# Cross-attention and experts in one program, with the first 512 tokens three expert pairs ahead

## The chip, the cores and the metric

One core of a Trainium2 chip runs the whole program. The metric is device time in microseconds (us) of one execution; lower is better. Engines are called by their profile names: PE (matmul; PEld is its weight load), DVE (vector), ACT (scalar), POOL (GpSimd) and SP (the queue that issues DMA).

## What is computed

A decoder layer over 4 batches of 256 tokens, width 256, all in float32:

```python
x = layernorm(x + self_attention(x))            # 32 heads of 64, 8 KV heads, window 128
x = layernorm(x + cross_attention(x, ctx))      # 16 heads of 16, 1601 keys per batch, lengths masked
x = layernorm(x + experts(x))
# experts, per token h:
probs = softmax(h @ router_w.T); comb = top-8 of 64, normalised
for e in 64: g, u = split(h @ wgu[e].T); acc += ((silu(g) * u) @ wd[e].T) * comb[:, e]
acc += sigmoid(h @ shared_gate.T) * shared_mlp(h)
```

## The kernel before

`decoder_layer` runs three programs one after the other: `self_attention`, `cross_attention`, `mixture_of_experts`. Each opens its own block, so every engine leaves one program before it enters the next. Within a program each engine has one queue written out by hand, and semaphores (`wait_ge`, `then_inc`) join them. An engine runs its own queue in order.

**Cross-attention.** A batch has 4 groups of 4 heads (g = 0 to 3), and a group has 13 key tiles. For each tile PE computes scores (L886), ACT takes exponentials in two halves (`exponentials`, L1405), and PE weighs the values into the bank pair `outs` (`weigh_values`, L906). In groups 0 to 2 PE and DVE also find the row maxima of the next group (L853, L1136), so group 3 of the last batch has nothing of that kind. When group 3 is through, a chain closes the batch: copy `outs` (ACT), turn it (`turn_outputs`, L921), divide (`normalize_outputs`, L1167 to L1173), turn again (`turn_attn`, L928), copy (L1429), output projection (`project_out`, L937), residual and statistics (`add_residual`, L1183 to L1192), a root on POOL (L1311), normalisation (L1197), a last turn (`turn_x2`, L945) and the copy into `keep.hT` (L1435), which holds the tokens of all batches, transposed. In batches 0 to 2 this chain lies among the key steps of the next batch; in batch 3 nothing lies beside it.

**Experts.** 64 routed experts and the shared one are 33 pairs (`N_PAIRS`), and the 1024 tokens are two halves c = 0, 1 of 512. A unit is one pair on one half: 66 units, in the order pair 0 half 0, pair 0 half 1, pair 1 half 0, and so on. Float32 products are made of three f32r products of parts (upper and rest), so a unit is 12 matmuls of 512 columns for gate and up (L1592) and 6 for down (L1604), which add into four PSUM banks `y_sum` over all pairs. PE's order is gate and up of unit n, then down of unit n - 2. Between the two lie tanh (ACT L1785), `gated` and `prod` (DVE L1698, L1701), `act_w` = prod times the router's weights (POOL L1749), the upper part (ACT L1797) and the rest (DVE L1689). Once in a pair the next pair's weights are split: upper part by ACT (L1766), rest by DVE (L1642).

Ahead of the units PE computes the router's logits (L1567), DVE and ACT make softmax, top 8 and `comb` (L1651 to L1679), PE turns `comb` (L1577), DVE copies it (L1683), SP stores it to DRAM (L1546) and loads it back, broadcast over partitions, as `mix_w` (L1540), three pairs ahead. After the last unit come `zT` (L1720), turns (L1630), statistics over all 8 token tiles (L1725, L1728), one root on POOL (L1760), normalisation (L1734) and 8 stores.

## Time and profile before

| | us |
|---|---|
| runs (3) | 1346.31, 1351.64, 1352.33; median 1351.64 |
| the profiled execution: its own time | 1352.95 |
| its span, first to last instruction | 1351.1 |
| mean granted TensorE clock | 0.956 |
| PE busy / PEld / DVE / ACT / POOL | 88% / 56% / 69% / 48% / 33% of the span |

The profiled execution's own time is 1.85 us above its span and 1.3 us above the median of the runs. Granted clock 1.00 is 2.4 GHz and 0.50 is 1.2 GHz. Self-attention takes the span up to about 415 us, cross-attention from there to about 1038 us, the experts the rest.

### The profile page before, as it was taken

Reading aid. Unit: us, or ns where it says so; the run is one execution under the profiler, and the core shown is the slowest. Engines: PE = TensorE matmul, PEld = TensorE weight load, DVE = VectorE, ACT = ScalarE, POOL = GpSimd, SP = SyncE. Lnnn points to the kernel's source line nnn. Section 1 sums busy time; section 2 is a strip of 40 time slices with the busy share of each in tenths; the row PEclk is TensorE's granted clock in tenths of the full one; section 3 lists DMA queues with packets and bytes.
Section 4 is the critical chain, followed back from the end, with each engine's and each line's share of the span. In section 5 each row is a group of like instructions: output and inputs, shape, how many; then the busy total and the mean of one; then the engine's idle time right before and its main releaser. Section 6 shows DMA issues by size and latency. Waiting matters only on the chain. (4 is left out here: it accounts for less than half of the span.)

```text
span 1351.1 us, 24842 instructions
## 1 busy us (share of the span) xinstructions
PE 1195.7 (88%) x7948; PEld 760.0 (56%) x7948; DVE 928.0 (69%) x1806; ACT 646.0 (48%) x1537; POOL 443.0 (33%) x590
## 2 busy tenths in 40 slices
PE   6898889889896989986998979988997899999996
PEld 2455455454455744564446634565444688888884
DVE  4756856756746877695876777696862677777775
ACT  1551541541632746683667746684664233333331
POOL 3644544635533700151004400161000134333332
PEclk9899899899998989998999989998997799999998
DMA  8000000000100010001000010000001233223320
GB/s 321 17 1 0 16 0 0 16 0 0 44 0 1 2 50 1 2 2 51 2 2 1 1 52 1 2 1 1 2 1 37 106 109 120 112 109 109 109 97 31
DMA packets 19534, 51.69 MB, mean 38 GB/s; under 512 B 3629, under 2 KB 7597, under 8 KB 19311
## 3 DMA queue, kind: packets, MB, share of 16 engines
q1 hardware_dynamic: 16959, 40.72, 8.7%
q10 hardware_dynamic: 2480, 9.77, 1.9%
q8 instruction: 52, 0.85, 0.3%
q14 instruction: 43, 0.35, 0.1%
HBM read 49.16 MB, written 1.32 MB: 37 GB/s over the span
## 5 line engine op out<-in xcount | busy, mean ns | idle before, releaser
L1405 ACT ACTIVATE probs<-xscore 128x512 f32<-128x512 f32 (+1 forms) x416 | 225.3, 593 | 119.5 <-PE xscore L886 117.3
L1136 DVE TENSOR_REDUCE mx_part<-wide 128x1 f32<-128x448 f32 x352 | 198.0, 617 | 22.1 <-PE wide L853 21.3
L1592 PE MATMUL gate_up<-h_parts,w_parts 128*128 128x512 f32 x792 | 197.9, 400 | 3.8 <-DVE w_parts L1642 3.8
L1592 PEld LDWEIGHTS gate_up<-h_parts,w_parts 128*128 128x128 f32 x792 | 153.0, 194 | 38.7 <-issue 4.0
L1749 POOL TENSOR_TENSOR act_w<-prod,mix_w 128x512 f32<-128x512 f32 x66 | 107.4, 1627 | 189.0 <-DVE prod L1701 162.7
L886 PE MATMUL xscore<-qTx,kTx 128*128 128x256 bf16 (+1 forms) x832 | 137.8, 283 | 24.3 <-DVE qTx L1161 9.0
L906 PE MATMUL outs<-probs,v 128*32 128x256 f32 (+2 forms) x1792 | 143.6, 395 | 0.1
L886 PEld LDWEIGHTS xscore<-qTx,kTx 128*128 128x128 bf16 (+1 forms) x832 | 63.7, 100 | 121.5 <-ACT probs L1405 80.1
L474 POOL TENSOR_TENSOR probs<-probs,rden 128x256 f32<-128x256 f32 (+1 forms) x128 | 101.8, 828 | 86.9 <-DVE rden L403 86.9
L518 ACT ACTIVATE probs<-score,negm 128x128 f32<-128x128 f32 (+1 forms) x256 | 104.2, 421 | 43.1 <-DVE negm L387 43.0
L1785 ACT ACTIVATE th<-gate_up 128x512 f32<-128x512 f32 x66 | 39.6, 599 | 175.0 <-PE gate_up L1592 175.0
L853 PE MATMUL wide<-kTx,qT 128*128 128x448 bf16 (+1 forms) x448 | 108.4, 343 | 2.3 <-ACT v L1395 1.9
L1604 PE MATMUL y_sum<-act_parts,w_parts 128*128 128x512 f32 x396 | 103.7, 397 | 4.5 <-DVE act_parts L1689 2.4
L306 PE MATMUL proj<-shared,xT 128*128 128x512 f32 x192 | 95.0, 627 | 11.7 <-DMA b_qkv<-in_qkv_b 10.0
L410 DVE COPY probsT<-turn 128x768 f32<-128x768 f32 x64 | 60.6, 947 | 60.4 <-PE turn L269 60.0
L458 POOL TENSOR_TENSOR y_sin<-hT,sin 128x256 f32<-128x256 f32 x80 | 88.5, 1130 | 41.2 <-DVE hT L365 41.1
L1698 DVE SCALAR_TENSOR_TENSOR gated<-th,gate_up 128x512 f32<-128x512 f32 x66 | 45.4, 688 | 76.2 <-ACT th L1785 76.2
L1604 PEld LDWEIGHTS y_sum<-act_parts,w_parts 128*128 128x128 f32 x396 | 74.1, 188 | 23.0 <-ACT act_parts L1797 4.1
L387 DVE TENSOR_REDUCE negm<-score 128x2 f32<-128x256 f32 (+1 forms) x128 | 64.7, 549 | 23.0 <-PE score L257 21.8
L753 PE MATMUL wide<-w_kv,ctxT 128*128 128x256 f32 (+1 forms) x272 | 73.6, 396 | 5.9 <-DVEq L1014 5.9
L906 PEld LDWEIGHTS outs<-probs,v 128*32 128x32 f32 (+2 forms) x1792 | 35.4, 108 | 67.3 <-issue 34.7
L784 PE MATMUL wide<-ident_bf,k_stack 128*128 128x128 bf16 (+1 forms) x832 | 56.1, 220 | 19.0 <-POOL k_stack L1293 12.4
(176 smaller groups left out, 1970.4 us busy)
## 6 DMA issues: line engine op xcount, KB each, us to landing
mix_w<-mix_rows SPq DMA_DIRECT2D x33, 512.0 KB, 3.9
weights<-in_pairs SPq DMA_DIRECT2D x33, 384.0 KB, 4.0
ctxT<-in_ctxT SPq DMA_DIRECT2D x3, 1601.0 KB, 7.0
shared<-in_qkv_wT ACTq DMA_DIRECT2D x3, 1024.0 KB, 10.1
w_out<-in_out_wT ACTq DMA_DIRECT2D x1, 2048.0 KB, 19.5
ctxT<-in_ctxT ACTq DMA_DIRECT2D x1, 1601.0 KB, 21.0
b_qkv<-in_qkv_b ACTq DMA_DIRECT2D x3, 512.0 KB, 11.1
xT<-in_xT SPq DMA_DIRECT2D x4, 256.0 KB, 2.7
```

Of the source, the lines that this page charges most:

```text
L306: mm = nc.tensor.matmul(proj[j % 2][:, :], xT[:, k, q * P:(q + 1) * P], w_qkv[:, k, c * CHUNK:(c + 1) * CHUNK], start=(k == 0), stop=(k == ...
L458: op = nc.gpsimd.tensor_tensor(y_sin[:, i % 3, :].rearrange("p (h d) -> p h d", d=DH)[:, :, lo:lo + DH // 2], y[:, i % 3, :].rearrange("p ...
L474: op = nc.gpsimd.tensor_tensor(p, p, rden[:, g % 3, q, two].unsqueeze(2).broadcast_to([P, HEADS_H, hi - lo]), ALU.mult)
L518: op = nc.scalar.activation(probs[:, h % PROB_SLOTS, side, lo:hi], score[:, h % 2, side, lo:hi], ACT.Exp, bias=negm[:, g % 3, q, m:m + 1], ...
L853: nc.tensor.matmul(max_bank(g, i)[:, 0:cols], qT0[:, h, q * P:(q + 1) * P], kT[:, h, lo:lo + cols], start=True, stop=True).then_inc(wide_d ...
L886: mm = nc.tensor.matmul(score[pair][0:n, e * T:(e + 1) * T], kT[:, g * GH + j, t * P:t * P + n], qT[:, g % 2, j, :], start=True, stop=True)
L906: mm = nc.tensor.matmul(outs[32 * j:32 * j + V_COLS, side_, :], v1[0:rows, v_tile, g * GH + j, :], probs[0:rows, (slot + j // 2) % 6, j % ...
L1136: nc.vector.tensor_reduce(mx_part[:, q, e, c - 1:c] if c else mx[:, q, e, 0:1], max_bank(g, i)[:, 0:cols], AX_X, ALU.max).then_inc(mx_read ...
L1405: nc.scalar.activation(probs[0:n, m % 6, :, :].rearrange("p e t -> p (e t)"), score[pair][0:n, :], ACT.Exp).then_inc(exp_done, 1)
L1592: mm = nc.tensor.matmul(gate_up[:, c, s, :], w_parts[:, slot, w, lo:lo + P], h_parts[:, h, k, c * HALF:(c + 1) * HALF], start=(i == 0), st ...
L1604: mm = nc.tensor.matmul(y[:, c, d, :], w_parts[:, slot, w, GU + d * P:GU + (d + 1) * P], act_parts[:, c, a, :], start=(first and i == 0), ...
L1749: nc.gpsimd.tensor_tensor(act_w[:, c, :], prod[:, c, :], mix_w[:, slot, c * HALF:(c + 1) * HALF], ALU.mult)\
```

## The change

The last batch of cross-attention and the experts become one program, `cross_attention_and_experts`. The expert code moves into a class `Experts` whose methods are called from each engine's queue.

- **SBUF and PSUM.** The experts' buffers are laid over those of cross-attention that are dead by then (`Room`), and their banks are those of `wide`, `outs`, `turn` and `score`. `w_parts` has 6 slots instead of 3; `mix_w` is two rings, one per half, of 256 KB per load instead of 512 KB.
- **Order of units.** Units 0, 1, 2 are pairs 0, 1, 2 on half 0. Then pair i + 3 on half 0 alternates with pair i on half 1, 30 times. Units 63, 64, 65 are pairs 30, 31, 32 on half 1.
- **Router in two parts.** Tiles 0 to 5 (batches 0 to 2) have their logits, softmax and top 8 among the steps of the last batch's group 3, tiles 6 and 7 after the batch is closed. Each part has its own store to DRAM and its own loads.
- **Early work.** Weight loads start in the last batch's group 0. ACT places the upper parts of weights 0 to 2 in group 1 and of `hT` of batches 0 to 2 in group 2. DVE splits the rests in group 3.
- **The closing chain.** The gate and up matmuls of units 0 to 2 stand between its PE steps. On ACT tanh of units 1 and 2 stand behind `act_place_act` of unit 0; on POOL `root` stands behind `pool_lead(0)`.
- **Waits.** PE waits between gate and up too (`gated_ready`, then `prod_ready`), where before it waited once ahead of both; tanh is released by `gate_done`.
- **The end.** Half 0 is complete three units before the end; its residual, turns, statistics and root are placed there, and after the last unit only half 1's are left.
- POOL's copy of x2 into `keep.x` and the wait `x2_kept` are gone.

```diff
-        cross_attention(nc, dram, keep)
-        mixture_of_experts(nc, dram, keep, scratch, out)
+        cross_attention_and_experts(nc, dram, keep, scratch, out)
...
+    S_LOGITS, S_COMB = 1, 9
...
+            def last_batch(b):                                   # PE
+                plain_groups(b)
+                g = N_GROUPS - 1
+                scores(b, g, 0)
+                for step in range(K_TILES):
+                    if step + 1 < K_TILES:
+                        scores(b, g, step + 1)
+                    weigh_values(b, g, step)
+                    if step == S_LOGITS:
...
+                        experts.pe_logits(pe, 0)
+                    if step == 3:
+                        turn_outputs(b, g - 1)
+                    if step == S_COMB:
+                        experts.pe_turn_comb(pe, 0)
...
+                experts.pe_gate(gate, 0, 0, (0,))
+                turn_outputs(b, g)
+                experts.pe_gate(gate, 0, 0, (1,))
+                experts.pe_up(up, 0, 0, (0,))
+                turn_attn(b)
+                experts.pe_up(up, 0, 0, (1,))
+                project_out(b)
...
+                experts.pe_gate(gate, 1, 0)
+                pe.wait_ge(experts.prod_ready, 1)
+                experts.pe_up(up, 1, 0)
+                pe.wait_ge(experts.w_rest_done, 3)
+                pe.wait_ge(experts.gated_ready, 2)
+                experts.pe_gate(gate, 2, 0)
+                turn_x2(b)
+                pe.wait_ge(experts.prod_ready, 2)
+                experts.pe_up(up, 2, 0)
...
+                experts.pe_logits(pe, 1)
+                experts.pe_rest(pe)
...
+            def last_batch(b):                                   # DVE
+                plain_groups(b)
+                experts.dve_split_h(dve, 0)
+                experts.dve_split_weights(dve, 0, 0, 0)
+                experts.dve_logits(dve, 0)
+                experts.dve_split_weights(dve, 1, 1, 1)
+                experts.dve_probabilities(dve, 0)
+                normalize_outputs(b, N_GROUPS - 2)
+                experts.dve_choose(dve, 0)
+                experts.dve_split_weights(dve, 2, 2, 2)
+                experts.dve_copy_comb(dve, 0)
+                experts.dve_split_h(dve, 1)
+                normalize_outputs(b, N_GROUPS - 1)
+                experts.dve_unit(dve, 0, early=True)
+                experts.dve_split_weights(dve, 3, 3, 0)
+                add_residual(b)
+                experts.dve_gated(dve, 1, 1, gu_banks[0])
+                normalize_rows(b)
+                experts.dve_prod(dve, 1, 1, gu_banks[0], early=True)
+                experts.dve_split_act(dve, 0, 0, early=True)
+                experts.dve_unit(dve, 2)
+                experts.dve_logits(dve, 1)
+                experts.dve_split_act(dve, 1, 1, early=True)
+                experts.dve_split_h(dve, 2)
+                experts.dve_probabilities(dve, 1)
+                experts.dve_choose(dve, 1)
+                experts.dve_split_act(dve, 2, 0)
+                experts.dve_rest(dve)
...
+            add_out_bias(B - 1)                                  # POOL
+            experts.pool_pad(pool)
+            experts.pool_lead(pool, 0)
+            root(B - 1)
+            experts.pool_lead(pool, 1)
+            experts.pool_lead(pool, 2)
+            experts.pool_rest(pool)
...
+                experts.act_tanh(act, 0, 0, gu_banks[0], early=True)      # ACT, after copy_outputs
+                copy_attn(b)
+                experts.act_place_weights(act, 3, 0, 32)
+                experts.act_place_act(act, 0, 0, early=True)
+                experts.act_tanh(act, 1, 1, gu_banks[0], early=True)
+                experts.act_tanh(act, 2, 0, gu_banks[0])
+                copy_hT(b)
...
+        def main(i, u, it=None):                                 # PE, 30 times: n = 2i + 3
+            pe.wait_ge(self.w_rest_done, pair + 1)
...
+            pe.wait_ge(self.gated_ready, used + 1)
+            self.pe_gate(self.gu_banks[0][0], (u + L) % S, 0)
+            pe.wait_ge(self.prod_ready, used + 1)
+            self.pe_up(self.gu_banks[0][1], (u + L) % S, 0)
+            if first:
+                self.pe_down(pe, 1, 1, 0)
+                pe.wait_ge(self.h_rest_done, 3)
+            else:
+                self.pe_down(pe, n - 2, (u + L - 1) % S, 0, last=False)
+                pe.wait_ge(self.gated_ready, n)
+            self.pe_gate(self.gu_banks[1][0], u % S, 1)
...
+            self.pe_up(self.gu_banks[1][1], u % S, 1)
+            if first:
+                self.pe_turn_comb(pe, 1)
+                self.pe_down(pe, 2, 2, 0)
+            else:
+                self.pe_down(pe, n - 1, (u - 1) % S, 1, first=(it is None and i == 1))
```

## Rows read from the trace of the kernel before

**Rows 1.** Stages (--windows): us, busy of PE, PEld, DVE, ACT, POOL, clock, DMA share, GB/s

```profile
1007.30:1025.20 17.90, 16.79 (x168) 5.98 (x168) 0.98 (x4) 14.59 (x27) 0.00 (x0) 1.00 0.00 1
1025.16:1038.80 13.64, 6.18 (x20) 4.07 (x20) 3.56 (x12) 2.03 (x4) 1.32 (x2) 0.63 0.00 0
1038.80:1068.45 29.65, 21.32 (x76) 17.53 (x77) 16.45 (x45) 7.46 (x13) 2.65 (x4) 0.65 0.33 115
1078.00:1332.00 254.00, 254.00 (x1104) 207.03 (x1103) 179.70 (x213) 90.69 (x153) 100.13 (x62) 1.00 0.29 103
```

**Rows 2.** Timeline (start, us, what, idle before and its releaser), the closing chain

```profile
1023.74 1.42 PE L906 MATMUL outs<-probs,v 128*32 128x256 f32 x16
1025.88 0.66 PE L921 MATMUL xturn<-ident,o_sb 128*128 128x128 f32 x4 [0.72 <-ACT o_sb L1411]
1027.67 0.66 PE L928 MATMUL xturn<-ident,shared 128*128 128x128 f32 x4 [1.14 <-DVE shared L1173]
1029.35 3.75 PE L937 MATMUL outs<-shared 128*128 128x256 f32 x8 [1.02 <-ACT shared L1429]
1033.24 0.76 DVE L1183 TENSOR_TENSOR z<-outs,x_bias 128x256 f32<-128x256 f32 x2 [5.63 <-PE outs L937]
1035.26 0.71 POOL L1311 TENSOR_TENSOR rstd<-var_eps,half_power 128x2 f32<-128x2 f32 x1 [101.72 <-DVE var_eps L1192]
```

**Rows 3.** Timeline, one key tile on ACT in group 2 of the last batch

```profile
998.87 1.09 ACT L1405 ACTIVATE probs<-xscore 128x512 f32<-128x512 f32 x2 [0.60 <-PE xscore L886]
```

**Rows 4.** Groups by line and form, 1038 to 1078 us: busy us, mean ns | idle before

```profile
L1567 PEld LDWEIGHTS y_sum<-w_router,hT 128*128 128x128 f32 x32 | 6.9, 332 | 3.3 <-DMA w_router<-in_router_wT 3.3
L1766 ACT ACTIVATE w_parts<-weights 128x768 fp32r<-128x768 f32 x3 | 2.5, 837 | 2.1 <-DMA weights<-in_pairs 2.1
```

**Rows 5.** Timeline, the router's chain over all 8 token tiles

```profile
1049.44 0.63 ACT L1773 ACTIVATE ex<-logit 128x512 f32<-128x512 f32 x1 [5.62 <-DVE logit L1657]
1055.40 0.69 DVE L1679 SCALAR_TENSOR_TENSOR comb<-chosen,trec 128x512 f32<-128x512 f32 x1
1057.26 1.28 DVE L1683 COPY combT<-y_sum 66x512 f32<-66x512 f32 x2 [1.17 <-PE y_sum L1577]
```

**Rows 6.** The chain that ended last (start, us, what): the router's weights through DRAM

```profile
1058.57 2.92 DMA mix_rows<-combT
1061.51 3.62 DMA mix_w<-mix_rows
```

**Rows 7.** Groups by line, 1078 to 1332 us

```profile
L1749 POOL TENSOR_TENSOR act_w<-prod,mix_w 128x512 f32<-128x512 f32 x62 | 101.5, 1638 | 158.3 <-DVE prod L1701 158.3
L1642 DVE TENSOR_TENSOR w_parts<-weights,w_parts 128x768 fp32r<-128x768 f32 x30 | 61.5, 2050 | 0.0
L1698 DVE SCALAR_TENSOR_TENSOR gated<-th,gate_up 128x512 f32<-128x512 f32 x61 | 42.0, 689 | 71.2 <-ACT th L1785 71.1
```

**Rows 8.** DVE L1642 over the span: ns min/median/max, first and last start

```profile
L1642 DVE TENSOR_TENSOR w_parts<-weights,w_parts x33: 951/2051/2053, 1043.9 to 1321.7; 128x768 fp32r<-128x768 f32 x33
```

**Rows 9.** Stretches of 2 us around the first `down` (--windows, as Rows 1)

```profile
1066.00:1068.00 2.00, 0.38 (x2) 0.00 (x0) 0.76 (x1) 1.32 (x3) 1.76 (x2) 0.96 1.00 338
1070.00:1072.00 2.00, 2.00 (x6) 1.54 (x6) 2.00 (x2) 0.00 (x0) 1.37 (x1) 0.50 0.97 391
```

**Rows 10.** Timeline, the end of the program

```profile
1331.36 1.55 PE L1604 MATMUL y_sum<-act_parts,w_parts 128*128 128x512 f32 x6
1336.94 1.63 PE L1604 MATMUL y_sum<-act_parts,w_parts 128*128 128x512 f32 x6 [0.96 <-DVE act_parts L1689]
1338.61 1.23 DVE L1720 TENSOR_TENSOR zT<-y_sum,hT 128x1024 f32<-128x1024 f32 x1 [0.69 <-PE y_sum L1604]
1339.75 2.74 DVE L1725 BATCH_NORM_STATS2 stats<-gate_up 128x6 f32<-128x256 f32 x8
1343.31 1.65 POOL L1760 TENSOR_TENSOR rstd<-var_eps,half_power 128x8 f32<-128x8 f32 x1 [7.97 <-DVE var_eps L1730]
1344.99 3.71 DVE L1734 TENSOR_SCALAR x<-gate_up,mean_var,rstd 128x256 f32<-128x256 f32 x8 [1.76 <-POOL rstd L1760]
```

More of the change, by code:

```diff
@@ L546, in cross_attention, with cross_attention_and_experts @@
+def cross_attention_and_experts(nc, dram, keep, scratch, out):
     K_TILES = KEY_TILES
@@ L649, in cross_attention @@
         turn = psum("xturn", [P, 512])
+        gu_banks = ((wide[:, 0, :], wide[:, 1, :]), (outs[:, :, :].rearrange("p s t -> p (s t)"), turn))
+        y_banks = ((wide[:, 2, :], wide[:, 3, :]), score)
+        experts = Experts(nc, ctx, dram, keep, scratch, out, (early, heads, queries, values, weighed), (gu_banks, y_banks), half_power)
         turn_bf = turn[:, :].bitcast(BF16)
@@ L969, in batch @@
                         scores(b, g, step + 1)
-                    if joined:
-                        key_step(b + 1, step - DELAY)
+                    key_step(b + 1, step - DELAY)
                     if step < K_TILES:
@@ L1306, in batch, with root @@
                   .then_inc(xb_ready, 1)
-                for step in range(JOINT_STEPS):
-                    if joined:
-                        key_step(b + 1, step - DELAY)
+            def root(b):
                 pool.wait_ge(var_ready, at(b, 1, 1))
                 nc.gpsimd.tensor_tensor(rstd[:, :], var_eps[:, :], half_power[:, 0:QT], ALU.pow).then_inc(ln_rstd, 1)
-                pool.wait_ge(x2_ready, at(b, QT, QT))
-                pool.sem_inc(keep.passed, 1)
-                nc.gpsimd.tensor_copy(keep.x[:, bass.ds(b * QT, QT), :], x2[:, :, :]).then_inc(x2_kept, 1)
+            def batch(b):
+                add_out_bias(b)
+                for step in range(JOINT_STEPS):
+                    key_step(b + 1, step - DELAY)
+                root(b)
             for step in range(KEY_STEPS):
@@ L1411, in copy_outputs, with copy_attn, copy_hT, batch @@
                 nc.scalar.activation(o_sb[:, :, :], outs[:, :, :], ACT.Copy).then_inc(o_copied, 1)
-            def batch(b, joined):
+            def copy_attn(b):
+                act.wait_ge(aturn_done, at(b, 1, 1))
+                for k in range(KT):
+                    nc.scalar.activation(attnT[:, k, :], turn[:, k * T:(k + 1) * T], ACT.Identity,
+                                         bias=v_bias[:, k:k + 1]).then_inc(attnT_copied, 1)
+            def copy_hT(b):
+                act.wait_ge(hturn_done, at(b, 1, 1))
+                nc.scalar.activation(keep.hT[:, :, bass.ds(b * T, T)], turn[:, :].rearrange("p (k t) -> p k t", k=KT),
+                                     ACT.Copy).then_inc(hT_copied, 1)
+            def batch(b):
                 for g in range(N_GROUPS - 1):
@@ L1423, in batch @@
                         copy_outputs(b, N_GROUPS - 1)
-                    if joined:
-                        key_step(b + 1, step - DELAY)
+                    key_step(b + 1, step - DELAY)
                     if step == S_ATTN:
-                        act.wait_ge(aturn_done, at(b, 1, 1))
-                        for k in range(KT):
-                            nc.scalar.activation(attnT[:, k, :], turn[:, k * T:(k + 1) * T], ACT.Identity,
-                                                 bias=v_bias[:, k:k + 1]).then_inc(attnT_copied, 1)
@@ L1431, in batch @@
-                if joined:
-                    for t in range(V_EARLY, K_TILES):
-                        copy_values(b + 1, t)
-                act.wait_ge(hturn_done, at(b, 1, 1))
-                nc.scalar.activation(keep.hT[:, :, bass.ds(b * T, T)], turn[:, :].rearrange("p (k t) -> p k t", k=KT),
-                                     ACT.Copy).then_inc(hT_copied, 1)
+                        copy_attn(b)
+                for t in range(V_EARLY, K_TILES):
+                    copy_values(b + 1, t)
@@ new lines, in batch, with last_batch @@
+                copy_hT(b)
+            def last_batch(b):
+                for g in range(N_GROUPS):
+                    for t in range(K_TILES):
+                        exponentials(b, g, t)
+                        if g == 1 and t == 1:
+                            act.wait_ge(hT_copied, at(b, 1, 0))
+                            experts.act_place_weights(act, 0, 0, 16)
+                        if g == 1 and t in (5, 8):
+                            experts.act_place_weights(act, t // 3, t // 3, 16)
+                        if g == 2 and t in (2, 4):
+                            experts.act_place_h(act, t // 2 - 1)
+                        if g == N_GROUPS - 1 and t == S_LOGITS + 3:
+                            experts.act_router(act, 0)
+                    copy_outputs(b, g)
+                experts.act_tanh(act, 0, 0, gu_banks[0], early=True)
+                copy_attn(b)
+                experts.act_place_weights(act, 3, 0, 32)
+                experts.act_place_act(act, 0, 0, early=True)
+                experts.act_tanh(act, 1, 1, gu_banks[0], early=True)
+                experts.act_tanh(act, 2, 0, gu_banks[0])
+                copy_hT(b)
+                act.wait_ge(hT_copied, at(b, 1, 1))
+                experts.act_place_h(act, 2)
+                experts.act_place_act(act, 1, 1, early=True)
+                experts.act_router(act, 1)
+                experts.act_place_act(act, 2, 0)
+                experts.act_rest(act)
```

856 lines of the change are left out of this document (503 added, 353 removed).

## The prediction

> **What bounds the kernel now.** I read the chain that ended last first: from 1078 us on it is PE's matmuls alone, so the experts' steady stretch is bound by PE. The view by stages gives its rate: PE is busy for all of 254.00 us and does 1104 matmuls, 0.230 us each at full clock [rows 1]. A unit of 18 is 4.14 us: 2.76 for gate and up, 1.38 for down. This is work that the change leaves as it is. The stage view then shows where PE is not full. Between 1025.16 us, the end of the last `weigh_values` (1023.74 + 1.42), and 1038.80 us PE works 6.18 us of 13.64, at a mean clock of 0.63 [rows 1, 2]: each step of the closing chain waits for the one before. From 1038.80 to 1068.45 us PE is busy 21.32 of 29.65 us at clock 0.65 [rows 1], and gets through three units' gate and up and the router, work that at 0.230 us a matmul is 8.3 us and a few us more. The timeline of the router names the waits: softmax and top 8 from 1049.44 to 1056.09 us, the copy of `combT` to 1058.54 [rows 5], then 2.92 us to DRAM and 3.62 us back [rows 6].
>
> From 1025.16 us to the end of the last down at 1338.57 (1336.94 + 1.63) [rows 2, 10] are 313.4 us. 66 units at 4.14 us would be 273.2. So 40.2 us lie there beside the units at full rate; that is what the change can win, and what it must still pay of it is counted below. After the last down stand another 12.5 us to 1351.1.
>
> **Ahead of the new hand-over.** (1) ACT in groups 1 and 2 gets three `act_place_weights` of 0.84 us [rows 4] and two `act_place_h` of 1024 elements, by elements 1.1 us each: 4.7 us. A key tile there has 1.09 us of exponentials and 0.60 idle [rows 3], so an insertion overruns its tile by 0.24 or 0.5 us, in all 1.7 us. PE runs a tile ahead and some of it is absorbed. Bounds 0 and 1.7; I take 0.5. (2) Group 3 is not idle on PE: 16.79 of 17.90 us busy, ACT 14.59 [rows 1], the two in turns. So what PE gets there is added. The logits of six tiles are 24 weight loads; 32 of them took 6.9 us at clock 0.50 [rows 4], 0.216 each, so 0.108 at full clock: 2.6 us. Turning six tiles of `comb` goes by the 0.66 us of four turns [rows 2]: 0.7, more likely than the 1.0 of that proportion, since the ends are modelled. ACT's router work (0.63 us for eight tiles [rows 5], 0.5 for six, and two small ones) is about 0.95 us, of which ACT's idle time hides 0.45: 0.5. In all 3.8. (3) Would `pe_turn_comb(0)` wait at step 9? The eight-tile chain from exponential to `comb` took 6.65 us [rows 5]. Six tiles are about 5.1, and `normalize_outputs` in the middle of it is another 1.1 (from the end of one turn to the start of the next [rows 2]). Counted by tiles of 17.90 / 13 = 1.38 us [rows 1] and the 2.6 us of logits, ACT reaches its router about 9.5 us into group 3, so `comb` is ready at +15.7; PE comes to the end of step 9 at about +17. No wait, with 1.3 us to spare. DVE has 16.9 us idle in group 3 before [rows 1], enough for the roughly 12 us placed there. So PE's end of group 3, called S, is 1025.16 + 0.5 + 3.8 = 1029.5.
>
> **The hand-over, from S.** The parts of unit 0's gate and up (0.69 us each) fill the waits of 0.72 and 1.14 us around the turns [rows 2]; turns end at S+1.5 and S+3.5, up ends at S+4.2, ACT's copy at S+4.5. `project_out` took 3.75 us, most of it at clock 0.50 (the stage's mean is 0.63) [rows 1, 2]; at full clock, now that PE has been busy, 1.8: S+6.3. Unit 1's gate and up: S+9.1.
>
> Here the first stall comes. `tanh` of unit 1 stands behind `act_place_act(0)`, that behind POOL's unit 0, that behind `prod(0)` (S+4.9) and `mix_w`. The store is issued when `combT` is copied, 2.3 us before S; 2.9 us and about 3 us later (half the bytes of a 3.62 us load) [rows 6] it is S+3.6: in time. POOL takes 1.64 us [rows 7], to S+6.6, so ACT is not late. But DVE's `split_weights(3)` starts at S+5.4 beside POOL. This split takes 951 ns alone and 2050 beside POOL's multiplication [rows 7, 8]; so it ends at S+7.5, `add_residual` takes 2.0 (1033.24 to 1035.26 [rows 2]) and `gated(1)` 0.69 [rows 7]: S+10.2. PE's gate of unit 2 waits 1.1 us. The Trainium skill (SBUF — State Buffer, Who interferes with whom) has it that a DVE instruction with two SBUF inputs and a GpSimd one that reads SBUF exclude each other for a whole instruction; by it each `split_act` that falls just behind POOL's start could lose 1.6 us where the row says 1.1, about 1 us more in all.
>
> Then gate(2), `turn_x2`, up(2) (S+13.7), logits of two tiles 0.9, down(0) (S+15.9), unit 3's gate and up (S+18.7), down(1) (S+20.1), unit 4 (S+22.9), turn of `comb` 0.2, down(2) (S+24.5). DVE keeps up: behind `prod(2)` (S+14.5) it does two tiles of router, three splits, one held by POOL, and is at `gated(3)` by S+20.4. The second store waits for that turn: `combT` is copied at S+23.6, so `mix_w` of half 1 lands at S+29.5, POOL's unit 4 ends at S+31.3, its split, behind POOL's unit 5, at S+33.6. PE wants down(4) at S+31.6: a wait of 2.0 us, and down(4) ends at S+35.0. A pause of that size before the first down (PE busy 0.38 of 2.00 us) was followed by a stretch at clock 0.50, six matmuls in 2 us instead of 8.7 [rows 9]; for that I add 0.7, bounds 0 and 4. So S+35.7 = 1065.2. In it are 7 gates and ups and 5 downs, 26.2 us; the other 9.5 are the 4.8 of the closing chain's and router's PE work and 4.7 of waits and clock.
>
> **Steady and end.** 59 units (gate and up 7 to 65, down 5 to 63) at 4.14 are 244.3. The added wait between gate and up: there is a boundary between up and down already, and the rate shows nothing for it (18 x 0.230 is the whole period). Bounds 0 and 0.03 us a unit, that is 2 us; I take 0.5. Per pair DVE has 6 x 0.69 + 2.05 = 6.2 us and POOL 3.3 [rows 7] against PE's 8.3, as before. `pe_turn_z(0)` adds 1.0 inside. That gives 1311.0. The last two downs with their waits are as before, 1332.91 to 1338.57 [rows 10], 5.7: 1316.7. After them half as many tiles remain: normalisation 3.71 to 1.86, root 1.65 to 1.03 (between the 0.71 for 2 elements and 1.65 for 8 [rows 2, 10]), statistics (2.74 for 8 tiles) and their aggregation 0.9 less, not half, since turning the first tiles still has to be waited for; 0.4 is lost to `dve_normalize(0)`, which stands ahead of `add_residual(1)`. 12.5 becomes 9.5. Span 1326.2, against 1351.1: 24.9 us less. With 1.85 us around the span 1328.0, and 1.3 less for the median's place: **1327 us**.
>
> **Rivals.**
> - *A, forecast:* the hand-over loses about 9.5 us beside the units. Chance 0.62, own range 1322 to 1333.
> - *B, the hand-over's queues bite:* ACT, POOL and DVE each run in order, and tanh, root and `gated` stand behind other work. If `combT` or `mix_w` is 5 us later than I have it, ACT and PE wait that long at unit 1; PE's clock then falls, and 20 us of its work at 0.333 instead of 0.230 us a matmul [rows 9] is 9 more. 1333 to 1341. For it: six instructions depend on the order of five queues. Against it: each lateness was counted with 1 us or more to spare. Chance 0.20. The Trainium skill (TensorE: Matmul & The Clock Gate, Architectural detail) says that ACT and DVE are strictly first in, first out, which is this rival's condition.
> - *C, all hidden:* ACT's insertions and PE's logits go into idle time and no clock falls: 3 + 3 us less, 1321. Against it: PE's 16.79 of 17.90 us. Chance 0.11.
> - *D, slower:* the new wait between gate and up costs at every unit. PE's weight loads (207.03 us of 254 [rows 1]) run ahead of its matmuls; if they can't pass that wait, one load of 0.19 us is exposed at gate and one at up, and 66 x 0.38 = 25 us eat the whole gain; above 0.48 us a unit it is over 1358. Against it: the boundary to down has waits too and shows no gap. Chance 0.03.
> - *E, no change:* the same at 0.28 to 0.48 us a unit, or B twice over: 1345 to 1358. Chance 0.04.
>
> A measurement of this kernel can tell about 0.5%, 6.8 us. Below 1344.9 lie A, B and C: faster 0.93; same 0.04; slower 0.03. The range reaches from C's value into most of B: 1320 to 1338.
>
> **What would show it.** PE's end of group 3 at 1029 to 1030; clock 1.00 from there on but for a dip near S+32; `project_out` near 1.8 us; PE idle about 1 us ahead of unit 2's gate and 2 ahead of down(4); DVE's fourth weight split at 2.05 us; a unit at 4.14 to 4.17 us to the end; 9.5 us after the last down. The prediction is wrong if the unit's period grows, if PE waits more than 3 us at any one place of the hand-over, or if groups 1 to 3 grow by more than 6 us.

## The result and the profile after

The changed kernel takes 1319.86 us (median of 4 runs, 1317.81 to 1321.71) against 1349.93 us for the kernel before (4 runs beside it, 1346.31 to 1352.33): a ratio of 0.9774, 95% interval 0.9751 to 0.9797, 30 us faster. The forecast was 1327 with a range from 1320: the sign was right, the gain was taken 5 to 7 us too small, and the time lies just below the range. The profiled execution took 1320.27 us, its span is 1318.4.

Stages of the kernel after, with the columns of [rows 1]: group 3 of the last batch, from there to the first `down`, the rest of the hand-over, 8 us more, and the steady stretch.

```profile
1005.05:1026.30 21.25, 20.07 (x199) 9.62 (x199) 12.02 (x38) 15.25 (x30) 0.11 (x1) 1.00 0.22 66
1026.30:1039.84 13.54, 12.72 (x65) 10.02 (x65) 9.90 (x20) 6.24 (x11) 3.67 (x3) 1.00 0.34 108
1039.84:1062.00 22.16, 22.16 (x98) 17.60 (x98) 16.09 (x35) 8.44 (x16) 6.81 (x5) 1.00 0.44 134
1062.00:1070.00 8.00, 8.00 (x37) 6.52 (x36) 5.63 (x8) 3.04 (x6) 3.35 (x2) 1.00 0.43 136
1070.00:1300.00 230.00, 230.00 (x1002) 187.08 (x1000) 162.55 (x196) 80.09 (x136) 91.47 (x56) 1.00 0.31 98
```

The 13.64 us of the closing chain in which PE was busy for 6.18 at clock 0.63 are now 13.54 us with 12.72 busy at clock 1.00, and hold three units' gate and up beside the chain. In the 22 us behind it PE never stops. The steady stretch does 1002 matmuls in 230 us, 0.230 us each as in [rows 1]: the new wait between gate and up costs nothing that this view can show, which rules out rivals D and E.

The hand-over on PE, kernel after, timeline with the columns of [rows 2]. L749 is gate and up, L775 down, L740 the turn of `comb`; L1491, L1506, L1513, L1522 and L1530 are L906, L921, L928, L937 and L945 of before.

```profile
1024.88 1.42 PE L1491 MATMUL outs<-probs,v 128*32 128x256 f32 x16
1026.22 0.97 PE L749 MATMUL wide<-h_parts,w_parts 128*128 128x512 f32 x3
1027.03 0.64 PE L1506 MATMUL xturn<-ident,o_sb 128*128 128x128 f32 x4
...
1030.50 1.97 PE L1522 MATMUL outs<-shared 128*128 128x256 f32 x8 [0.33 <-ACT shared L2081]
1032.12 3.12 PE L749 MATMUL wide<-h_parts,w_parts 128*128 128x512 f32 x12
1035.73 1.62 PE L749 MATMUL wide<-h_parts,w_parts 128*128 128x512 f32 x6 [0.49 <-DVE gated L912]
...
1039.82 1.64 PE L775 MATMUL wide<-act_parts,w_parts 128*128 128x512 f32 x6
...
1048.20 0.38 PE L740 MATMUL xscore<-ident,comb 128*66 128x128 f32 x2
1048.34 1.64 PE L775 MATMUL wide<-act_parts,w_parts 128*128 128x512 f32 x6
...
1057.00 1.58 PE L775 MATMUL xscore<-act_parts,w_parts 128*128 128x512 f32 x6
1058.42 2.96 PE L749 MATMUL wide<-h_parts,w_parts 128*128 128x512 f32 x12
```

S, the end of group 3 on PE, is 1024.88 + 1.42 = 1026.30. `project_out` takes 1.97 us where it took 3.75 [rows 2]. The forecast wait at unit 2's gate is there, 0.49 us instead of 1.1. The one ahead of down(4), at 1057.00, is not.

The second trip through DRAM and what follows it, kernel after, timeline. SPq is SP's queue, and the second number of its rows is the time taken to issue.

```profile
1048.62 0.42 DVE L907 COPY combT<-xscore 66x256 f32<-66x256 f32 x1 [1.92 <-PE xscore L740]
1049.07 0.34 SPq L675 DMA_DIRECT2D mix_rows<-combT  x1
1050.72 1.83 SPq L660 DMA_DIRECT2D mix_w<-mix_rows  x3
1053.76 2.55 POOL L1016 TENSOR_TENSOR act_w<-prod,mix_w 128x512 f32<-128x512 f32 x2 [5.69 <-issue]
1055.82 1.04 DVE L927 TENSOR_TENSOR act_parts<-act_w,act_parts 128x512 fp32r<-128x512 f32 x1 [2.02 <-ACT act_parts L1079]
1056.93 1.23 PEld L775 LDWEIGHTS xscore<-act_parts,w_parts 128*128 128x128 f32 x6 [0.19 <-issue]
```

The store (66 KB) is over in 1.65 us, from 1049.07 to the first load's issue at 1050.72. The data are in place at 1053.7, POOL does two units in 2.55 us, and DVE's split ends at 1056.86; PE's weight load for down(4) starts at 1056.93. The chain is through with a margin of 0.07 us.

The end, kernel after, timeline; it answers to [rows 10].

```profile
1303.19 3.33 PE L775 MATMUL xscore<-act_parts,w_parts 128*128 128x512 f32 x12
1307.48 1.64 PE L775 MATMUL xscore<-act_parts,w_parts 128*128 128x512 f32 x6 [0.95 <-DVE act_parts L927]
1309.15 1.29 DVE L976 TENSOR_TENSOR zT<-xscore,hT 128x512 f32<-128x512 f32 x2
1311.19 1.43 DVE L990 BATCH_NORM_STATS2 stats<-xscore 128x6 f32<-128x256 f32 x4 [0.75 <-PE xscore L785]
1313.17 1.01 POOL L1026 TENSOR_TENSOR rstd<-var_eps,half_power 128x4 f32<-128x4 f32 x1 [6.33 <-DVE var_eps L995]
1314.22 1.90 DVE L1003 TENSOR_SCALAR x<-xscore,mean_var,rstd 128x256 f32<-128x256 f32 x4 [1.12 <-POOL rstd L1026]
```

Downs 63 and 64 run back to back (x12), and one wait of 0.95 us remains ahead of the last. From the last down's end at 1309.12 to the end of the span are 9.28 us.

**One part of the difference is no effect of the change.** Line groups of ACT's copy of `outs` in the last batch, of the kernel before and then of the kernel after; the last numbers are the first and last start, in groups 0 and 3.

```profile
L1411 ACT ACTIVATE o_sb<-outs x4: 597/598/598, 962.0 to 1025.2; 128x512 f32<-128x512 f32 x4
```

```profile
L2076 ACT ACTIVATE o_sb<-outs x4: 597/597/601, 959.9 to 1026.4; 128x512 f32<-128x512 f32 x4
```

Up to group 0 of the last batch both kernels run the same work but for POOL's copy of x2, and over the 12 profiled executions of this study group 0's copy starts anywhere from 954.9 to 962.0 us. From the same copy to the end of the span the changed kernel takes 358.53 and 358.47 us in its two executions. So the experiments are compared from this copy on ("from group 0"). The kernel before was profiled once, so its own 389.12 us has no repetition beside it.

The columns are: the start of ACT's copy of `outs` in group 0; from it to the copy in group 2; from there to the copy in group 3; from there to the end of the last down; from there to the end of the span; and the last four together. All in us, each length worked out from the timelines of the profiled execution:

```
kernel                 group 0   0 to 2   group 3   to last   tail   from
                       at                           down             group 0
before                 961.98    45.23    18.01     313.35    12.53  389.12
after                  959.87    45.23    21.26     282.76     9.28  358.53
after, again           960.13    45.24    21.26     282.76     9.21  358.47
bare chain             957.77    45.24    21.26     297.25     9.28  373.03
bare chain and router  955.58    45.23    18.03     311.35     9.21  383.82
comb late              957.97    45.24    20.59     292.81     9.29  367.93
comb at step 5         961.92    45.23    26.02     283.20     9.23  363.68
tanh after up          954.87    45.23    21.26     287.93     9.21  363.63
two stores             957.63    45.23    21.26     286.99     9.19  362.67
end together           955.06    45.23    21.26     281.88    10.97  359.34
ACT copies twice       961.14    47.38    21.25     283.03     9.20  360.86
four score banks       957.85    45.23    20.22     282.58     9.22  357.25
```

The change is worth 389.12 - 358.53 = 30.6 us from group 0 on. The prediction's span had 24.9.

### The profile page after: what moved, and what is told of

Same layout as the page of the kernel before. It is cut to its first block, busy times and chain, and to the rows that moved or that the text cites. A ratio compares the mean times of both kernels' runs of the same rounds, so it can differ in the third digit from the quotient of the medians.

```text
span 1318.4 us, 24651 instructions
## 1 busy us (share of the span) xinstructions
PE 1180.1 (90%) x7948; PEld 747.9 (57%) x7948; DVE 925.4 (70%) x1820; ACT 646.0 (49%) x1541; POOL 441.3 (33%) x586
## 4 chain that ended last, share of the span: by engine, by line
PE 49%; issue 8%; DVE 7%; ACT 3%; POOL 2%; DVEq 0%; ACTq 0%; POOLq 0%
PE outs L1491 8%; PE xscore L1471 7%; PE wide L749 7%; PE wide L1438 6%; PE wide L775 3%; PE outs L749 3%; PE xturn L749 3%; PE xscore L775 3%; PE wide L1338 2%; ACT probs L2070 2%; PE wide L1369 2%; PE xscore L1338 1%; DVE mx_part L1766 1%; DVE qTx L1791 1%; DVE kTx L1701 1%
## 5 line engine op out<-in xcount | busy, mean ns | idle before, releaser
L1491 PE MATMUL outs<-probs,v 128*32 128x256 f32 (+2 forms) x1792 | 143.8, 395 | 0.1
L306 PE MATMUL proj<-shared,xT 128*128 128x512 f32 x192 | 93.2, 616 | 12.6 <-DMA b_qkv<-in_qkv_b 10.8
L749 PE MATMUL wide<-h_parts,w_parts 128*128 128x512 f32 x420 | 103.6, 394 | 0.5 <-DVE gated L912 0.5
L749 PEld LDWEIGHTS wide<-h_parts,w_parts 128*128 128x128 f32 x420 | 78.4, 188 | 19.2 <-issue 1.3
L1491 PEld LDWEIGHTS outs<-probs,v 128*32 128x32 f32 (+2 forms) x1792 | 35.4, 108 | 67.4 <-issue 34.7
L1766 DVE TENSOR_REDUCE mx<-wide 128x1 f32<-128x257 f32 x96 | 36.3, 419 | 49.8 <-PE wide L1438 41.7
L1073 ACT ACTIVATE th<-wide 128x512 f32<-128x512 f32 x35 | 21.0, 599 | 100.7 <-PE wide L749 100.7
L912 DVE SCALAR_TENSOR_TENSOR gated<-th,wide 128x512 f32<-128x512 f32 x35 | 24.1, 688 | 61.3 <-ACT th L1073 61.3
```

Source lines behind the costliest of these rows:

```text
L306: mm = nc.tensor.matmul(proj[j % 2][:, :], xT[:, k, q * P:(q + 1) * P], w_qkv[:, k, c * CHUNK:(c + 1) * CHUNK], start=(k == 0), stop=(k == ...
L749: mm = nc.tensor.matmul(bank[:, :], self.w_parts[slot][:, w, lo:lo + P], self.h_parts[c][:, h, k, :], start=(k == 0 and i == 0), stop=(k = ...
L1491: mm = nc.tensor.matmul(outs[32 * j:32 * j + V_COLS, side_, :], v1[0:rows, v_tile, g * GH + j, :], probs[0:rows, (slot + j // 2) % 6, j % ...
L1766: nc.vector.tensor_reduce(mx_part[:, q, e, c - 1:c] if c else mx[:, q, e, 0:1], max_bank(g, i)[:, 0:cols], AX_X, ALU.max).then_inc(mx_read ...
```

## The experiments

### The changed kernel again

No edit.

> The changed kernel itself once more, on the same chip as the runs beside it. Theory: the differences of 1 to 2 us between the traces ahead of the last batch's group 1 are variation from execution to execution, so they come out with other sizes or signs here, while everything from group 1 of the last batch on repeats within 0.3 us a stage. Rival (the removed copy of x2 and the new layout speed up batches 0 to 2): the first key phase and the batches show the same gains against the kernel before as the first trace did.

1320.51 us (5 runs, 1318.13 to 1321.94) against 1346.96 (11 runs): ratio 0.9796 [0.9773, 0.9819]. The changed kernel's median repeats within 1 us; the kernel before is 3 us faster here than in the first set, so the medians are now 26.45 us apart, where they were 30.07. The medians thus tell the gain only to some 3 us, and 1320.51 lies at the very edge of the forecast's range; what shows that the forecast was too small is the comparison from group 0 on, 30.6 against 24.9.

The expectation came true in one half: every stage behind group 0 repeats within 0.1 us. The other half did not: group 0 comes at 960.13 us, 1.9 us ahead of the kernel before, where the first execution was 2.1 ahead. By these two alone the rival (a gain from the dropped copy of x2) would stand. The other executions speak against it: from batch 0's first copy of `outs` to batch 1's the kernel before takes 153.71 us and the eleven others 151.69 to 153.89; from batch 2's to batch 3's it takes 148.92 and they take 146.99 to 149.58. A gain of the size of this scatter is not excluded, as the kernel before has one trace.

### The closing chain without units between its steps

```diff
-                experts.pe_gate(gate, 0, 0, (0,))
                 turn_outputs(b, g)
-                experts.pe_gate(gate, 0, 0, (1,))
-                experts.pe_up(up, 0, 0, (0,))
                 turn_attn(b)
-                experts.pe_up(up, 0, 0, (1,))
                 project_out(b)
+                turn_x2(b)
+                experts.pe_gate(gate, 0, 0)
+                experts.pe_up(up, 0, 0)
```

ACT, DVE and POOL get their work on unit 0 behind the chain in the same way.

> The gates and ups of units 0 to 2 stand behind the closing chain instead of between its steps; all else is as in the changed kernel. Theory (the interleaving is worth what PE idles and what its clock loses in the chain): the chain is exposed again, some 8 us of idle PE between the end of group 3 and the last turn, and clock 0.50 for part of what follows; the time grows by 8 to 14 us over the changed kernel, to 1328 to 1334 us. Rival (the gain comes from early router and weights, and the chain would hide in the queues anyway): within 3 us of the changed kernel's 1320.

1331.84 us (4 runs), 0.9874 [0.984, 0.9908] of before; from group 0 on 373.03, 14.5 us more than the changed kernel. PE in this kernel, timeline:

```profile
1025.12 0.63 PE L1506 MATMUL xturn<-ident,o_sb 128*128 128x128 f32 x4 [0.92 <-ACT o_sb L2074]
1026.88 1.11 PE L1513 MATMUL xturn<-ident,shared 128*128 128x128 f32 x4 [1.14 <-DVE shared L1801]
1029.02 3.75 PE L1522 MATMUL outs<-shared 128*128 128x256 f32 x8 [1.02 <-ACT shared L2079]
1036.48 1.11 PE L1530 MATMUL xturn<-ident,z 128*128 128x128 f32 x4 [3.71 <-DVE z L1824]
1037.25 7.39 PE L749 MATMUL wide<-h_parts,w_parts 128*128 128x512 f32 x24
1046.57 4.58 PE L749 MATMUL wide<-h_parts,w_parts 128*128 128x512 f32 x12 [1.93 <-DVE gated L912]
```

PE's three waits of [rows 2] are back to within 0.2 us, and so is `project_out` at 3.75. The five waits here are 8.7 us, where the changed kernel has 0.33 and 0.49 in their place: 7.9 us of waiting. The rest is the clock, 0.50 from 1028 to 1036 us and 0.72 and 0.79 in the next two stretches of 8 us. The four steps of the chain take 6.6 us against 3.8 in the changed kernel (0.64, 0.60, 1.97, 0.60), the 24 matmuls 7.39 us where 24 at 0.230 are 5.5, and the 12 behind them 4.58 where the changed kernel's take 2.96: 6.3 us. Together that is 14.2 of the 14.5. From group 0 on this is just above the 8 to 14 expected, 1331.84 lies in the 1328 to 1334, and the rival is out. The interleaving carries about half of the whole gain.

### And the router's first part behind the chain too

The kernel above, with the logits, softmax, top 8 and turn of `comb` of tiles 0 to 5 moved out of group 3 to behind the chain:

```diff
-                    if step == S_LOGITS:
-                        experts.pe_logits(pe, 0)
-                    if step == S_COMB:
-                        experts.pe_turn_comb(pe, 0)
...
                 project_out(b)
                 turn_x2(b)
+                experts.pe_logits(pe, 0)
                 experts.pe_gate(gate, 0, 0)
                 experts.pe_up(up, 0, 0)
+                experts.pe_turn_comb(pe, 0)
```

> The closing chain stands bare on PE, as in the experiment before it that cost 14.5 us from group 0 of the last batch on, and the logits, softmax, top 8 and turn of comb for the first six token tiles move behind it too, ahead of unit 0. Undone on top of that: the part of the early router. Theory (the router's chain and its trip through DRAM are hidden only because they lie in group 3): group 3 becomes 3.3 us shorter (back to 18.0), but softmax to comb (6.7 us before for eight tiles) and store and load (5.0 us) now end about 13 us after the logits, while PE has only three units' gate and up (8.3 us) to fill them, and tanh of unit 1 stands behind the first act_w; so 8 to 16 us more than the bare chain after S, 5 to 13 us in all from group 0 on. That would bring the kernel to 1336 to 1345 us, near the kernel before. Rival (the early router gains only what it costs in group 3, as units 0 to 2 cover the chain): within 3 us of the bare chain, 1329 to 1335 us.

1341.98 us (10 runs), 0.996 [0.9939, 0.9981] of before; from group 0 on 383.82, 10.8 more than the bare chain. Group 3 gives back 3.2 us and the way to the last down takes 14.1 more. PE in this kernel, timeline:

```profile
1030.97 5.22 PE L720 MATMUL wide<-w_router,hT 128*128 128x65 f32 x24
1038.14 5.21 PE L749 MATMUL wide<-h_parts,w_parts 128*128 128x512 f32 x12 [1.95 <-ACT sgate L1062]
1045.81 2.98 PE L749 MATMUL wide<-h_parts,w_parts 128*128 128x512 f32 x12 [1.80 <-DVE gated L912]
1054.29 5.46 PE L749 MATMUL wide<-h_parts,w_parts 128*128 128x512 f32 x12 [5.50 <-DVE gated L912]
```

The last wait is that for `mix_w`: `combT` is stored at 1045.10, POOL starts at 1051.01, and tanh of unit 1 stands behind it. So, with the chain bare, 3.2 us paid in group 3 save 14.1 later, inside the 8 to 16 expected, and the rival is out. What is left to before, 389.12 - 383.82 = 5.3 us, is 3.3 in the tail and 2.0 ahead of the last down.

### `comb` turned later

```diff
-                    if step == S_COMB:
-                        experts.pe_turn_comb(pe, 0)
...
                 project_out(b)
+                experts.pe_turn_comb(pe, 0)
```

> The first router part is turned behind the output projection instead of at step 9 of group 3, so its weights go to DRAM about 10 us later. Theory (the prediction's rival B is a real mechanism, only not reached): tanh of unit 1 on ACT waits behind unit 0's act_w, so PE's gate of unit 2 starts about 7 us later than in the changed kernel (where it starts 9.4 us after the end of group 3), its clock falls to 0.50 for some of the work, and the execution is 7 to 12 us longer. Rival (the lateness is absorbed by later slack): under 3 us longer.

1327.64 us in one run, +9.4 from group 0, as the theory had it (7 to 12). Timeline of PE in this kernel:

```profile
1030.32 2.99 PE L749 MATMUL wide<-h_parts,w_parts 128*128 128x512 f32 x12
1040.58 2.90 PE L749 MATMUL wide<-h_parts,w_parts 128*128 128x512 f32 x6 [7.27 <-DVE gated L912]
1043.98 2.69 PE L749 MATMUL wide<-h_parts,w_parts 128*128 128x512 f32 x6
```

This is rival B's mechanism: ACT, held by `act_place_act(0)`, can't reach tanh of unit 1; PE waits 7.27 us at unit 2's gate, and six matmuls then take 2.90 us instead of 1.62. Its condition is strict order within ACT and DVE, as the Trainium skill (TensorE: Matmul & The Clock Gate, Architectural detail) states it. The trace agrees: ACT is idle for 10.07 us up to `act_place_act(0)` at 1038.60, and tanh of unit 1 follows at 1039.13, though its gate and up were done by 1033.31. It did not strike the changed kernel, where PE turns `comb` 4.0 us before S and not 6.0 behind it.

### `comb` turned earlier

```diff
-    S_LOGITS, S_COMB = 1, 9
+    S_LOGITS, S_COMB = 1, 5
```

> The turn of comb for tiles 0 to 5 stands behind step 5 of group 3 instead of step 9. comb is ready 1.5 us before PE comes to the end of step 9; four steps of 1.4 us earlier PE would be there about 4 us before comb is ready. Theory: PE waits about 4 us at this turn, group 3 grows from 21.3 to about 24 to 25 us (PE's scores stand ahead of ACT by one tile, which takes 1 us of the wait away), and nothing is won later, since mix_w was in time; span from group 0 on +3 to +4 us. Rival: PE's slack in group 3, which is paced by the turn-taking of ACT and PE, absorbs it: under 1 us.

1327.52 us in one run; group 3 takes 26.02 us, 4.8 more than with step 9, and from group 0 on it is +5.2: more than the 3 to 4 expected, and far from the rival. The turn in this kernel and the step behind it, timeline of PE:

```profile
1022.90 0.85 PE L740 MATMUL wide<-ident,comb 128*66 128x128 f32 x6 [3.41 <-DVE comb L896]
...
1025.00 1.04 PE L1471 MATMUL xscore<-qTx,kTx 128*128 128x256 bf16 x4
```

The wait itself is 3.41 us. The rest is what the expectation left out: the granted clock is 0.57 from 1024 to 1028, and scores of a tile take up to 1.04 us where they take 0.60 to 0.88 elsewhere. Step 9 has 1.5 us to spare (`comb` at 1020.80, PE at 1022.30), so the prediction's 1.3 us stands.

### The second store twice

```diff
+        if part:
+            sp.dma_start(self.pad.rearrange("a e t -> (a e) t"), self.combT[:, :]).then_inc(self.scratch_in, 16)
+            sp.wait_ge(self.scratch_in, 32)
```

> Ahead of the second store of router weights a dummy store of six tiles is made and waited for, so half 1's weights come about 2.5 us later, as late as the prediction had them. Theory (the predicted stall of 2.0 us ahead of the first half-1 down and the clock's fall behind it are what was mis-sized): PE now waits 2.3 to 3 us ahead of that down where it waited 0.2, and if a wait of that size lets the clock fall, a stretch at 0.50 follows and costs 1 to 2 us more. Rival (other slack covers it): PE waits under 1 us there and the clock stays at 1.00.

1322.12 us in one run, +4.2 from group 0. Timeline of PE and of SP's queue in this kernel:

```profile
1046.83 0.33 SPq L677 DMA_DIRECT2D mix_pad<-combT  x1
1049.32 0.33 SPq L679 DMA_DIRECT2D mix_rows<-combT  x1
1057.40 1.73 PE L779 MATMUL xscore<-act_parts,w_parts 128*128 128x512 f32 x6 [2.48 <-issue]
1058.93 4.45 PE L753 MATMUL wide<-h_parts,w_parts 128*128 128x512 f32 x12
```

The extra store took 2.49 us and PE waited 2.48: so the margin in the changed kernel is nearly zero, as its own rows say. The wait was followed by a clock of 0.70 and then 0.50, and the next twelve matmuls took 4.45 instead of 2.96 us. The forecast's 2.0 us of wait and 0.7 of clock are this very event, here at 2.5 us of wait and 1.5 of slower matmuls; in the changed kernel only the lateness that starts it is missing. Wait and clock are both as the theory had them.

### tanh released after up, as before

```diff
-        act.wait_ge(self.gate_done, n + 1)
+        act.wait_ge(self.up_done, n + 1)
```

> Tanh waits for the end of up again, as before the change, instead of for the end of gate. Theory (the earlier tanh is what removed the wait of 1.4 us ahead of the second last down): that wait comes back, 1.0 to 1.5 us at the end; the steady unit stays at 4.15 us; the hand-over loses about 1 us at unit 2's gate. In all 2 to 3 us longer. Rival (the wait went because of the order of the last units): the end is unchanged.

1320.41 us in one run, which looks like no change; but its group 0 came 5 us early, and from group 0 on it takes 5.1 us more. Timeline of PE in this kernel, in the hand-over and at the end:

```profile
1026.69 1.97 PE L1522 MATMUL outs<-shared 128*128 128x256 f32 x8 [1.51 <-ACT shared L2081]
1032.92 1.64 PE L749 MATMUL wide<-h_parts,w_parts 128*128 128x512 f32 x6 [1.50 <-DVE gated L912]
1037.61 1.08 PE L720 MATMUL xscore<-w_router,hT 128*128 128x65 f32 x8 [1.22 <-issue]
...
1302.08 1.56 PE L775 MATMUL xscore<-act_parts,w_parts 128*128 128x512 f32 x6
1305.06 1.63 PE L775 MATMUL xscore<-act_parts,w_parts 128*128 128x512 f32 x6 [1.43 <-DVE act_parts L927]
1307.65 1.64 PE L775 MATMUL xscore<-act_parts,w_parts 128*128 128x512 f32 x6 [0.96 <-DVE act_parts L927]
```

The wait of 1.43 us between the last downs is back. So the small edit in the waits, by which tanh starts six matmuls sooner, is worth about 1.3 us at the end and 3.9 in the hand-over (unit 7's gate starts 36.0 us behind S, where it was 32.1), and nothing in the steady stretch. The expectation of 2 to 3 us in all missed in the hand-over, where it had 1: PE waits 1.51 us ahead of `project_out` for 0.33, as tanh of unit 0 now stands in ACT's queue ahead of `copy_attn` until up is done, 1.50 at unit 2's gate for 0.49, and 1.22 ahead of the logits for none.

### The end's work of half 0 behind the last unit

`dve_add_residual(0)`, `dve_statistics(0)` and `pe_turn_z(0)` were moved behind the last down, beside those of half 1.

```diff
-            if m == n:
-                self.dve_add_residual(dve, 0)
-            if m == n + 1:
-                self.dve_statistics(dve, 0)
         self.dve_split_act(dve, self.N_UNITS - 1, (self.N_UNITS - 1) % 2)
-        self.dve_normalize(dve, 0)
+        self.dve_add_residual(dve, 0)
         self.dve_add_residual(dve, 1)
+        self.dve_statistics(dve, 0)
         self.dve_statistics(dve, 1)
+        self.dve_normalize(dve, 0)
```

> Half 0's residual, turns and statistics stand behind the last unit again, with half 1's. Theory: from the end of the last down to the end of the span 9.3 us become 12 to 13.5, and the last three units lose the 0.9 us of half 0's turns, so 2 to 3 us net. Rival (the end is bound by the stores, which wait on each other): under 1 us.

1316.2 us in one run; from group 0 on 359.34, +0.8. The tail grows by 1.7 us, and 0.9 us ahead of it comes back, since PE has no turns among its last units. The 2 to 3 us expected were missed: having half 0's end early is worth 0.8 us net. Of the 3.3 us by which the tail is shorter than before, 1.6 stay even so (12.53 against 10.97): there are two roots of four tiles each now, and both fall away from the chain, as POOL does half 0's while DVE is at half 1's statistics, and half 1's while DVE normalises half 0. In [rows 10] DVE waits 1.76 us for the one root of eight.

### ACT's early copies twice

> ACT does each of the five placings of groups 1 and 2 twice, 4.7 us of work more there. Theory (DVE's maxima bound these groups and PE runs ahead, so ACT's insertions cost nothing until they use up that lead): from the end of group 0 to the end of group 2 the stage grows by 0 to 2 us, at the doubled placings of hT, 2.1 us each. Rival (they were paid already, hidden by variation): it grows by 2 us or more.

The three `act_place_weights` and two `act_place_h` in groups 1 and 2 were each preceded by the same copy into the rests' place, where DVE overwrites it later:

```diff
+        if twice:
+            self.nc.scalar.activation(self.w_parts[slot][:, 1, :], self.weights[:, raw, :], ACT.Copy)
```

1323.92 us in one run. Groups 0 to 2 take 47.38 us against 45.23 in the kernel before and in the changed one. The first 4.7 us of copies cost nothing, the second 4.7 us cost 2.15, which is at the edge between the two expectations. And they cost it elsewhere than expected: 1.70 us lie between the copies of groups 0 and 1 (24.53 us apart for 22.83), at the three doubled weights, and 0.45 in the next group (22.85 for 22.40), at the doubled `hT`. There is room for one insertion in a tile, not for two.

### Four banks for the scores of group 3

By its waits PE may run two tiles ahead of ACT instead of one; scores of odd tiles go to two banks of `wide`, and the turned `comb` to unit 0's banks. DVE's fourth weight split stands behind `gated` of unit 2. Two of the changed places are shown:

```diff
+        def score_bank(four, t, pair):
+            return wide[:, 2 + pair] if four and t % 2 else score[pair]
...
-                    pe.wait_ge(exp_done, at(b, N_S, max(m - 1, 0)))
+                    pe.wait_ge(exp_done, at(b, N_S, max(m - 3 if four and t > 1 else m - 1 if t != 1 or not four else m - 3, 0)))
```

> In the last batch's group 3 the scores alternate over four PSUM banks instead of two, so PE can compute a tile's scores before ACT has read the last tile's; the fourth weight split stands behind gated of unit 2. Theory (group 3 is bound by PE and ACT taking turns at two banks, 1.38 us a tile, where ACT needs 1.10): group 3 goes from 21.1 us to 17.5 to 18.5, the hand-over loses 0.4 us of waiting, 3 to 4 us in all, 1316 us. Rival (PE is the bound there, with the logits in it): under 1 us.

1316.43 us (6 runs, 1311.78 to 1319.46), 0.9763 [0.9739, 0.9788] of before, against 0.9796 for the changed kernel beside it. The intervals overlap; from group 0 on it is 1.3 us faster, of the 3 to 4 expected, and group 3 takes 20.22 us, not 17.5 to 18.5. Two exponentials follow each other at 1.12 us where ACT is the pace, but the logits still cost ACT their whole wait, in this kernel as in the changed one:

```profile
1009.71 1.09 ACT L2076 ACTIVATE probs<-wide 128x512 f32<-128x512 f32 x2 [2.74 <-PE wide L1475]
```

PE's own order is as it was: the scores of tile 3 stand behind the logits in its queue, and more banks don't change that. This is the fastest version run, by 1.3 us from group 0 on.

## Why the prediction missed, by its own steps

What bounds the kernel, and where the gain comes from, held: PE's steady rate is unchanged, the closing chain is filled (14.5 us by the bare chain), the router's chain is hidden (10.8 us), the tail is shorter (3.3). The range missed by the sum of terms, most of them taken too high:

- **Groups 0 to 2**, 0.5 forecast, 0.00 measured. The doubled copies cost 2.15 us, so there is slack for one set of them and not for two.
- **Group 3**, 3.8 forecast, 3.25 measured. The logits hold PE for 2.73 us (1008.83 to the next start, 1011.56) for 2.6, `comb` for 0.68 (1022.30 to 1022.98) for 0.7; these two are the whole, and ACT's router, put at 0.5, costs nothing. PE came to the turn of `comb` 1.5 us after it was ready, for 1.3 forecast.
- **Hand-over**, 35.7 forecast from S to the end of down(4), 32.1 measured (unit 7's gate starts at 1058.42). This is the step that failed. PE wants down(4) at S+30.7 instead of S+31.6, as the fourth split starts 0.6 us sooner than put (1031.12, S+4.8), right behind `prod(0)`, so that the wait at unit 2's gate is 0.49 and not 1.1; the split itself took its 2.01 us beside POOL, for 2.05. And the wait of 2.0 us with 0.7 of clock ahead of down(4) did not come: -2.7. The prediction gave the second trip 2.9 us for the store, read from one of 264 KB [rows 6]; the store of 66 KB took 1.65. POOL's two units took 2.55 us where 3.3 were put, and `combT` was copied 0.9 us sooner (1049.04, S+22.7, for S+23.6). In all the operand of down(4) is ready at S+30.6 and not S+33.6, 0.1 us ahead of PE's weight load. Adding one store brought wait and clock back.
- **Steady stretch**, 245.8 forecast, about 246.4 measured (1058.42 to 1304.8, halving the x12 row). 0.5 us for the new wait and 1.0 for `pe_turn_z(0)` were not too much; which of the terms is 0.6 short was not followed.
- **The last two downs**, "as before", 5.7 forecast, 4.3 measured (1304.8 to 1309.12). The change list said that tanh is released by `gate_done`, and the prediction never followed it to the place where the path runs through tanh. tanh after up brings the 1.43 us back.
- **Tail**, 9.5 forecast, 9.28 measured. But half 0's early end, from which the prediction worked it out, gives only 0.8 us of it net; 1.6 of the 3.3 stay when half 0 is done late, which fits the wait for the root that is gone.

The six differences add up to -5.7 us: the 24.9 forecast against 30.6. The other 1 to 2 us down to 1319.86 are the place of the executions: group 0 comes anywhere within 7 us. Rival C gave 1321, nearest of the cases. Two of its three conditions held, ACT's insertions cost nothing and no clock fell; the third did not, as group 3 did cost 3.25 us. That its number is near is in part luck. The low end of the range was drawn at C, and nothing below it was thought of: that the last downs and the tail could gain too, and that the prefix can come several us early.

What stays open: why groups 0 to 2 hide one set of copies wholly, by which slack; whether what four banks did not win (1.3 of 3 to 4 us) could be had with the logits in two parts; and how far the 389.12 us of the kernel before repeat.

## What to carry to other kernels

When the end of one stage waits on itself step by step, put independent matmuls of the next stage between the steps, and count both what they fill and the clock that they keep up: here half the gain of 30.6 us. A DMA trip's duration must be scaled to the size of the store before a wait is forecast from it, and a changed release (here tanh after gate) is to be followed into every place where its engine lies on the path, the end above all. Where a common prefix varies by several us between executions, compare from an event behind it: here the stages behind it repeated within 0.1 us in the kernel that was profiled twice, so that one execution could tell 1 us.

## What the runs showed of the hardware

- A store of `combT` from 66 partitions to DRAM, issue to release of the loads behind it, took 1.65 us for 66 KB (1049.07 to 1050.72), 2.51 for 198 KB (1024.23 to 1026.74) and 2.92 for 264 KB [rows 6]: about 1.2 us and 6.4 ns per KB, an estimate from these three.
- Three idle times of PE of 1.2 to 1.5 us between 1025.2 and 1037.6 us, with tanh after up, left the granted clock at 1.00; one of 2.48 (two stores) was followed by 0.50 and one of 3.41 (`comb` at step 5) by 0.57. The length of a single idle time doesn't settle it: in the bare chain three of 0.92, 1.14 and 1.02 us between 1024.2 and 1029.0, with steps of 0.63 and 1.11 us between them, came with 0.70 from 1026 to 1028 and 0.50 behind it.
- DVE and POOL hold each other up by order of start. DVE and POOL in the kernel after, timeline of two meetings:

```profile
1031.12 2.01 DVE L839 TENSOR_TENSOR w_parts<-weights,w_parts 128x768 fp32r<-128x768 f32 x1
1037.08 0.68 DVE L927 TENSOR_TENSOR act_parts<-act_w,act_parts 128x512 fp32r<-128x512 f32 x1
1031.06 1.27 POOL L1016 TENSOR_TENSOR act_w<-prod,mix_w 128x512 f32<-128x512 f32 x1 [19.16 <-DVE prod L920]
1037.24 1.68 POOL L1016 TENSOR_TENSOR act_w<-prod,mix_w 128x512 f32<-128x512 f32 x1 [1.45 <-DVE prod L920]
```

At 1031 POOL starts first and takes 1.27 us, as alone (with `comb` turned later it starts at 1037.30, DVE is idle until 1039.74, and it takes 1.27), and DVE's split takes 2.01 for 0.95; at 1037 DVE starts first and takes its 0.68, and POOL takes 1.68. The Trainium skill (SBUF — State Buffer, Who interferes with whom) has it that the port pair that the two share is an exclusive lock, and that the order of issue decides who blocks. By it the split would end 0.95 us behind POOL's end at 1032.33, at 1033.28, and it ends at 1033.13: the trace agrees to within 0.15 us. So the 1.64 us of [rows 7], which the prediction used for POOL, hold some waiting for DVE, and in the hand-over, where DVE was elsewhere, 1.27 was the right price.
